# Second expert MLP: the first matrix copied to a fixed place and used as the stationary operand, 39 slots for 40

## The chip, the cores and the metric

One core of a Trainium2 chip. The metric is the device time of one execution in microseconds (us), the median of several executions of the same program. The kernel before has a median of 2769.37 us over 3 runs (2767.53 to 2771.38).

## The reference, cut to what matters

Four blocks run one after the other on 4096 tokens of 256 numbers: a four-layer attention, a small mixture of experts, a gated block, and a second mixture of experts. Only the last is touched. Everything is float32.

```
idx = argmax(softmax(x @ Wr + br));  gates = max of the same softmax        # 8 experts, one per token
xn  = layernorm(x) * ln_g + ln_b
h   = relu(xn @ W1[idx] + b1[idx])         # 256 -> 1024
y   = (h @ W2[idx] + b2[idx]) * gates      # 1024 -> 256
out = x + y
```

## The kernel before, in words

**The stage.** The second mixture is sparse: each token goes through its own expert alone. In `tail`, DVE works out for every token a row of the DRAM tensor `order`, so that the tokens of one expert stand together and each expert begins on a multiple of 128 rows. POOL scatters the rows there (L1332; a row holds the normalized token, the token itself, its gate and its number). A block of 128 rows is a slot. `SLOTS` is 40, and `owner_i` holds the expert of each slot. Then five engines run the same loop over the slots, each with its own `step(n, b, pair)`, called by `slots`: n is the slot, b its parity. Some steps at both ends are written out, the middle is a hardware loop of two steps.

**One slot, engine by engine.**
- SP (`fetch`, L989 to L999) brings two parts of slot n from `order` into double buffers: `in_n` (the normalized tokens, L995) and `in_r` (the rest, L999). The first waits until PE has transposed slot n-2 (`xs_pe`), the second until DVE has finished the result of slot n-2 (`y_dve` at n-1). Both stand in one queue, in program order: in_n of slot n+1 stands behind in_r of slot n.
- PE (`step`, L1124 to L1162), in this order for step n: the up product of slot n (L1141: 4 matmuls of 512 columns, stationary `xn_t`, moving `w1` of the slot's expert, address from a register); the two transposes of the tokens of slot n+1 (L1149); the down product of slot n-1 (L1155: 8 matmuls of 256 columns, stationary `h_t`, moving `w2`); and eight transposes of the hidden rows of slot n (L1162).
- ACT: scales and shifts the transposed tokens into `xn_t` (L1228), and applies bias and ReLU to the transposed hidden values (L1236).
- DVE: copies the up product out of PSUM into `h_rows` for the transposes (two copies, L1553); adds the down bias (L1560), casts the token number (L1563), applies gate and residual (L1565).
- POOL: scatters the result rows to the output (L1348).

The float32 matmul shows in the trace as two pairs of a weight load (PEld) and a matmul (PE); a transpose shows as one pair. All 8 experts' matrices lie in the tile `arena`: four are loaded by SP ahead of the stage, four by POOL after the scatter (L951, L952), while the first slots already run.

```
up = not isinstance(n, int) or 0 <= n < SLOTS
down = not isinstance(n, int) or n > 0
```

Of the kernel before, what the change touches and what calls it, by code (L numbers as in the profile page):

```python
# [22 lines left out]
NT = S // P  # L23
NG = L * NC
F = 4 * E
FC = F // P
NX = 8
# [1 line left out]
MC = D1 // P  # L29
XW = 2 * EH * F  # L30
PAY = 2 * E + 4
SLOTS = NT + NX
I32 = mybir.dt.int32
F32R = mybir.dt.float32r
HW1 = H + 1
# [785 lines left out]
def tail(nc, d, out, x, ident, bank, order, filled):  # L821

    with ExitStack() as ctx:
# [22 lines left out]
        def whole(at, n, pattern, **sizes):  # L846
# [15 lines left out]
        w1 = arena[:, 0:NX * XW].rearrange("p (x w) -> p x w", x=NX)[:, :, 0:EH * F].rearrange("p x (k f) -> p x k f", k=EH)  # L862
        w2 = arena[:, 0:NX * XW].rearrange("p (x w) -> p x w", x=NX)[:, :, EH * F:].rearrange("p x (f n) -> p x f n", f=FC)
# [13 lines left out]
        hid = shared("hid2", FC, CW)  # L877
# [24 lines left out]
        owner_i = ctx.enter_context(nc.sbuf_tensor("owner_i", [1, SLOTS], I32))  # L902
# [3 lines left out]
            logits eb_in zero picked expd mgt_pe mgt_act bias_pe bias_dve ex_pe ex_dve held2  # L906
            pool2 u_pe u_act prod o_pe o_dve ahead ob_done
            w_late w_in b2_in const_in ranks_pe dest_done owners sent n_in0 n_in1 r_in0 r_in1
            xs_pe xs_act hr_pe hr_dve ht_pe ht_act y_pe y_dve out0 out1 held3""".split()
        s = {n: ctx.enter_context(nc.semaphore("f_" + n)) for n in names}  # L910
        by_row = "b (c t p) e -> p (b c) t e"
        x_in = d["L0_attn_x"].rearrange(by_row, p=P, t=CT)
# [4 lines left out]
        rt_lo = ew_lo[:, :, :].rearrange("p k n -> p (k n)")[:, EH * CW:3 * EH * CW].rearrange("p (b k n) -> p b k n", b=2, k=EH)  # L917
        mgt = rt[:, 0, :, :].rearrange("p k n -> p (k n)")
        rt_c = arena[:, EH * S:EH * S + EH * CW].rearrange("p (k n) -> p k n", k=EH)
        h_rows = hid[:, 0:2, :].rearrange("p f n -> p (f n)")  # L920
        h_t = hid[:, 2:4, :].rearrange("p f n -> p (f n)").rearrange("p (f n) -> p f n", f=FC)
        xn_t = hid[:, 4, 0:EH * P].rearrange("p (k n) -> p k n", k=EH)
        y_b = hid[:, 5, 0:E]
# [8 lines left out]
        def after(eng, what, value):  # L932

            if not isinstance(value, int) or value > 0:
                eng.wait_ge(what, value)

        def slots(eng, step):

            for n in range(-1, 4):
                step(n, n % 2, n // 2)  # L940
            with eng.Fori(2, SLOTS // 2 - 1) as pair:
                for b in range(2):
                    step(2 * pair + b, b, pair)
            for n in range(SLOTS - 2, SLOTS + 1):
                step(n, n % 2, n // 2)

        block = ctx.enter_context(nc.Block())
# [7 lines left out]
        def _(sp):  # L955
# [32 lines left out]
                sp.wait_ge(s["w_in"], 32 * (e + 1))  # L988
            sp.dma_start(b2, d["L1_ffn_b2"].rearrange("x e -> (x e)").partition_broadcast(P)).then_inc(s["b2_in"], 16)  # L989

            def fetch(n, b, first):
                if not first:
                    sp.wait_ge(s["xs_pe"], n - 1)
                    sp.sem_inc(s["held3"], 1)
                sp.dma_start(in_n[b], order[bass.ds(P * n, P), 0:E]).then_inc(s[f"n_in{b}"], 16)  # L995
                if not first:
                    sp.wait_ge(s["y_dve"], n - 1)
                    sp.sem_inc(s["held3"], 1)
                sp.dma_start(in_r[b], order[bass.ds(P * n, P), E:PAY]).then_inc(s[f"r_in{b}"], 16)  # L999

            sp.wait_ge(s["sent"], 16 * NT)
            fetch(0, 0, True)
            fetch(1, 1, True)
            with sp.Fori(1, SLOTS // 2) as pair:
                for b in range(2):
                    fetch(2 * pair + b, b, False)

        @block.tensor
        def _(pe):
# [113 lines left out]
            def expert(n):  # L1123
                return pe.value_load(owner_i[0:1, bass.ds(n, 1)], min_val=0, max_val=NX - 1)  # L1124

            def step(n, b, pair):


                up = not isinstance(n, int) or 0 <= n < SLOTS
                down = not isinstance(n, int) or n > 0  # L1130
                if up:
                    e = expert(n)
                if down:
                    e_down = expert(n - 1)
                if up:
                    after(pe, s["xs_act"], n + 1)
                    after(pe, s["w_in"], 32 * (e + 1))
                    after(pe, s["hr_dve"], n)
                    for q in range(2):
                        for k in range(EH):  # L1140
                            mm = pe.matmul(bank[1 + q][:, :], xn_t[:, k, :],  # L1141
                                           w1[:, bass.ds(e, 1), k, 512 * q:512 * q + 512].rearrange("p x f -> p (x f)"),
                                           start=(k == 0), stop=(k == EH - 1))
                    mm.then_inc(s["hr_pe"], 1)
                if not isinstance(n, int) or n + 1 < SLOTS:
                    after(pe, s[f"n_in{1 - b}"], 16 * (pair + (b + 1)))
                    after(pe, s["xs_act"], n + 1)
                    for k in range(EH):
                        mm = pe.transpose(bank[0][:, k * P:(k + 1) * P], in_n[1 - b][:, k * P:(k + 1) * P], ident[:, :])  # L1149
                    mm.then_inc(s["xs_pe"], 1)  # L1150
                if down:
                    after(pe, s["ht_act"], n)
                    after(pe, s["y_dve"], n - 1)
                    for f in range(FC):
                        mm = pe.matmul(bank[5][:, 0:E], h_t[:, f, :], w2[:, bass.ds(e_down, 1), f, :].rearrange("p x n -> p (x n)"),  # L1155
                                       start=(f == 0), stop=(f == FC - 1))
                    mm.then_inc(s["y_pe"], 1)
                if up:
                    after(pe, s["hr_dve"], n + 1)
                    after(pe, s["ht_act"], n)  # L1160
                    for f in range(FC):
                        mm = pe.transpose(bank[3 + f // 4][:, (f % 4) * P:(f % 4 + 1) * P], h_rows[:, f * P:(f + 1) * P], ident[:, :])  # L1162
                    mm.then_inc(s["ht_pe"], 1)

            pe.wait_ge(s["owners"], 1)
            slots(pe, step)
# [2 lines left out]
        def _(act):  # L1169
# [53 lines left out]
            def step(n, b, pair):  # L1223
                if not isinstance(n, int) or n + 1 < SLOTS:
                    after(act, s["xs_pe"], n + 2)
                    after(act, s["hr_pe"], n + 1)
                    for k in range(EH):
                        ins = nc.scalar.activation(xn_t[:, k, :], bank[0][:, k * P:(k + 1) * P], ACT.Identity,  # L1228
                                                   bias=lng[:, 1, k:k + 1], scale=lng[:, 0, k:k + 1])
                    ins.then_inc(s["xs_act"], 1)  # L1230
                if not isinstance(n, int) or 0 <= n < SLOTS:
                    e = act.value_load(owner_i[0:1, bass.ds(n, 1)], min_val=0, max_val=NX - 1)
                    after(act, s["ht_pe"], n + 1)
                    after(act, s["y_pe"], n)
                    for f in range(FC):
                        ins = nc.scalar.activation(h_t[:, f, :], bank[3 + f // 4][:, (f % 4) * P:(f % 4 + 1) * P], ACT.Relu,  # L1236
                                                   bias=b1[:, bass.ds(e, 1), f])
                    ins.then_inc(s["ht_act"], 1)

# [5 lines left out]
        def _(pool):  # L1245
            k = s["pool2"]
# [103 lines left out]

            slots(pool, step)
            for b in range(2):
                pool.wait_ge(s[f"out{b}"], 16 * (SLOTS // 2))

        @block.vector
        def _(dve):
# [189 lines left out]
            V.tensor_copy(dest_i[:, :], dest[:, :]).then_inc(s["dest_done"], 1)  # L1546

            def step(n, b, pair):
                if not isinstance(n, int) or 0 <= n < SLOTS:
                    after(dve, s["hr_pe"], n + 1)  # L1550
                    after(dve, s["ht_pe"], n)
                    for q in range(2):
                        ins = V.tensor_copy(h_rows[:, 512 * q:512 * q + 512], bank[1 + q][:, :])  # L1553
                    ins.then_inc(s["hr_dve"], 1)
                if isinstance(n, int) and not 0 < n <= SLOTS:
                    return
                e = dve.value_load(owner_i[0:1, bass.ds(n - 1, 1)], min_val=0, max_val=NX - 1)
                b = 1 - b
                after(dve, s["y_pe"], n)
                V.tensor_tensor(y_b, bank[5][:, 0:E], b2[:, bass.ds(e, 1), :].rearrange("p x e -> p (x e)"), ALU.add)  # L1560
# [4 lines left out]
                V.scalar_tensor_tensor(out=res[b], in0=y_b, scalar=in_r[b][:, E:E + 1], in1=in_r[b][:, 0:E],  # L1565
                                       op0=ALU.mult, op1=ALU.add).then_inc(s["y_dve"], 1)

            dve.wait_ge(s["b2_in"], 16)
# [47 lines left out]
```

## Time and profile before

| | |
|---|---|
| median of 3 runs | 2769.37 us |
| the profiled execution | 2771.24 us |
| its span in the trace | 2769.5 us |
| TensorE busy over the span | 85% |
| first fetch of the slots until the end of the span | 2406.2 to 2769.5 us |

The span is what the trace covers; the execution's own time is 1.7 us longer. Times in the rows below count from the span's start. A row of the timeline gives start, duration, engine, line, operation, what it writes and reads, how many were merged, and in brackets how long the engine was idle before it and for whom it waited.

### The profile page before, as it was taken

The page shows a single profiled execution, that of the slowest core. Times are in us where ns is not written, and L with a number is a line of the kernel's source. Part 1 is how long each engine was busy: PE and PEld are TensorE (multiplying, and loading weights), DVE is VectorE, ACT ScalarE, POOL GpSimd, SP SyncE. Part 2 cuts the span into 40 slices and gives each one's busy share as a digit, 9 for nine tenths or more (in the row PEclk, how much of TensorE's full clock was granted, in tenths as well). Part 3 has the DMA queues.
Part 4 walks back from the last instruction along what each step waited for, and adds up shares of the span by engine and source line. Part 5 has one row for each costly group of instructions (what it writes and reads, how often), then busy time and mean ns, then how long its engine had stood idle before and what let it go on. Part 6 is the DMA issues. An engine that isn't in the chain of part 4 may idle for free. (4 is left out here: it accounts for less than half of the span.)

```text
span 2769.5 us, 29472 instructions
## 1 busy us (share of the span) xinstructions
PE 2365.1 (85%) x9260; PEld 1688.8 (61%) x9261; DVE 1683.4 (61%) x2667; ACT 1170.7 (42%) x2005; POOL 1404.3 (51%) x1023
## 2 busy tenths in 40 slices
PE   4568989989989998998998998868998997199997
PEld 3245656656656666656665665767776776066665
DVE  3787787777777777777778778353776442122222
ACT  4455565555555555555555553221001331033332
POOL 2866766765776765775766776150222221511111
PEclk9779999999999999999999999966999997599999
DMA  5211211221211221111121111040001000631110
GB/s 168 65 50 39 69 44 53 69 69 46 69 39 58 69 69 46 54 53 50 54 61 38 38 46 38 0 119 0 1 1 61 1 1 31 226 110 47 49 44 26
DMA packets 106414, 150.42 MB, mean 54 GB/s; under 512 B 30076, under 2 KB 64048, under 8 KB 105520
## 3 DMA queue, kind: packets, MB, share of 16 engines
q1 hardware_dynamic: 99632, 127.80, 15.4%
q0 software_dynamic: 6656, 21.05, 2.1%
q8 instruction: 66, 1.08, 0.2%
q14 instruction: 60, 0.49, 0.1%
HBM read 83.46 MB, written 26.62 MB: 40 GB/s over the span
## 5 line engine op out<-in xcount | busy, mean ns | idle before, releaser
L745 DVE TENSOR_TENSOR double<-double,tu 128x1024 f32<-128x1024 f32 x320 | 393.4, 1229 | 212.1 <-POOL tu L577 197.9
L341 PE MATMUL bank<-xt,at_w 128*128 128x512 f32 x768 | 385.7, 635 | 78.8 <-DVE cosv L671 72.6
L418 PE MATMUL bank<-mp_w,hid 128*128 128x256 f32 x2048 | 452.4, 379 | 0.0
L418 PEld LDWEIGHTS bank<-mp_w,hid 128*128 128x128 f32 x2048 | 388.9, 190 | 53.5
L466 ACT ACTIVATE cosv<-bank,bt 128x512 f32<-128x512 f32 x192 | 131.2, 683 | 472.6 <-PE bank L341 451.9
L341 PEld LDWEIGHTS bank<-xt,at_w 128*128 128x128 f32 x768 | 142.9, 199 | 284.1 <-DVE cosv L671 157.6
L568 POOL TENSOR_SCALAR var_eps<-mv 128x4 f32<-128x4 f32 x72 | 17.2, 239 | 486.7 <-DVE mv L661 484.0
L529 ACT ACTIVATE hid<-bank,fcb 128x512 f32<-128x512 f32 x256 | 176.3, 690 | 146.6 <-PE bank L401 145.5
L399 PE MATMUL bank<-xt_hi,fc_hi 128*128 128x512 f32 x512 | 215.8, 421 | 18.8 <-DVE cosv L671 16.1
L401 PE MATMUL bank<-xt_hi,fc_lo 128*128 128x512 f32 x512 | 201.1, 393 | 0.0
L400 PE MATMUL bank<-xt_lo,fc_hi 128*128 128x512 f32 x512 | 200.9, 392 | 0.0
L1348 POOL DMA_INDIRECT out<-rows,toki x40 | 39.0, 975 | 284.2 <-DVE rows L1565 268.6
L1258 POOL TENSOR_SCALAR ve<-mv 128x4 f32<-128x4 f32 x24 | 9.8, 408 | 339.2 <-DVE mv L1366 339.1
L686 DVE TENSOR_TENSOR x<-x,bank 128x512 f32<-128x512 f32 x128 | 84.6, 682 | 158.7 <-PE bank L418 155.1
L671 DVE SCALAR_TENSOR_TENSOR cosv<-bank,cosv 128x512 f32<-128x512 f32 x192 | 130.9, 682 | 66.1 <-ACT bank L470 66.0
L1553 DVE COPY hid<-double 128x512 f32<-128x512 f32 x80 | 51.5, 686 | 179.9 <-PE double L1141 179.9
L1155 PE MATMUL bank<-arena,hid 128*128 x640 | 149.8, 388 | 2.5 <-ACT hid L1236 2.5
L1141 PE MATMUL double<-arena,hid 128*128 x320 | 147.1, 603 | 1.7 <-ACT hid L1228 1.2
L365 PE MATMUL bank<-brow,sel 128*128 128x512 f32 x128 | 70.0, 547 | 78.4 <-DVE ham L694 53.5
L470 ACT ACTIVATE bank<-cosv,magic 128x512 f32<-128x512 f32 x192 | 132.9, 692 | 6.2
L399 PEld LDWEIGHTS bank<-xt_hi,fc_hi 128*128 128x128 f32 x512 | 96.5, 189 | 59.7 <-DVE cosv L671 28.6
L481 ACT ACTIVATE xn<-x,nb,rs 128x256 f32<-128x256 f32 x256 | 132.1, 587 | 1.1 <-POOL nb L574 1.1
(223 smaller groups left out, 5234.8 us busy)
## 6 DMA issues: line engine op xcount, KB each, us to landing
rol<-ring SPq DMA_DIRECT2D x96, 448.0 KB, 3.4
filt<-c_filter SPq DMA_DIRECT2D x32, 512.0 KB, 4.0
order<-c_fill SPq DMA_DIRECT2D x40, 258.0 KB, 3.1
arena<-L_ffn_W SPq DMA_DIRECT2D x8, 1024.0 KB, 6.2
arena<-L_ffn_W POOLq DMA_DIRECT2D x8, 1024.0 KB, 7.7
rol<-ring SPq DMA_DIRECT2D x192, 32.0 KB, 3.0
rows<-order SPq DMA_DIRECT2D x40, 130.0 KB, 2.1
rows<-order SPq DMA_DIRECT2D x40, 128.0 KB, 2.2
```

The source lines that it names most:

```text
L341: mm = pe.matmul(C[i % 2], at_w[:, k, j, P * e:P * e + P], xt1[:, k, :], start=(k == 0), stop=(k == EH - 1))
L399: pe.matmul(C[f % 2], hi, xt2_hi[:, k, :], start=(k == 0), stop=False)
L400: pe.matmul(C[f % 2], hi, xt2_lo[:, k, :], start=False, stop=False)
L401: mm = pe.matmul(C[f % 2], lo, xt2_hi[:, k, :], start=False, stop=(k == EH - 1))
L418: mm = pe.matmul(D[b][:, t * E:(t + 1) * E], hid[:, f, at:at + P], mp_w[:, f, :], start=False, stop=(t == 1 and f == FC - 1))
L466: A(to, C[i % 2], ACT.Identity, scale=TURN, bias=bt[:, l, i:i + 1])
L470: A(C[i % 2], to, ACT.Identity, bias=magic[:, 0:1]).then_inc(s["w_act"], 1)
L481: ins = A(to(t), xc[:, g % NC, t, :], ACT.Identity, scale=rs[i][:, t:t + 1], bias=nb[i][:, t:t + 1])
L529: A(hid[:, f, :], C[f % 2], ACT.Gelu, bias=fcb[:, f:f + 1]).then_inc(s["gelu"], 1)
L745: V.tensor_tensor(o, i0, i1, f).then_inc(s["ham_step"], 1)
L1141: mm = pe.matmul(bank[1 + q][:, :], xn_t[:, k, :], w1[:, bass.ds(e, 1), k, 512 * q:512 * q + 512].rearrange("p x f -> p (x f)"), start=(k ...
L1155: mm = pe.matmul(bank[5][:, 0:E], h_t[:, f, :], w2[:, bass.ds(e_down, 1), f, :].rearrange("p x n -> p (x n)"), start=(f == 0), stop=(f == ...
```

## The change: what it does

- The up product changes its roles. For each of the 8 blocks of 128 hidden values, and each half of the 256 inputs, W1's 128x128 block is the stationary operand and `xn_t` (128 tokens) the moving one: 16 matmuls of 128 columns in place of 4 of 512. The hidden values come out with the hidden index on the partitions, so the eight transposes (L1162) and DVE's two copies (L1553) go.
- DVE copies the whole W1 of the next slot's expert (128x2048) to one of two fixed places in the tile `x`, which is dead by then. A stationary operand so needs no address from a register.
- `xn_t`, `h_t`, `y_b` and their PSUM banks become double. ACT's ReLU waits for each half of the up product apart.
- In PE's step the transposes of slot n+1 now stand ahead of the up product of slot n, and the down product of slot n-1 is the last thing in a step.
- SP's fetches are written out for all slots; their waits are the same two.
- `SLOTS` is 39: 32 full blocks and at most 7 more.

```diff
-SLOTS = NT + NX
+SLOTS = NT + NX - 1
...
-            with eng.Fori(2, SLOTS // 2 - 1) as pair:
+            with eng.Fori(2, SLOTS // 2) as pair:
...
-            for n in range(SLOTS - 2, SLOTS + 1):
+            for n in range(SLOTS // 2 * 2, SLOTS + 1):
...
-            def fetch(n, b, first):
-                if not first:
-                    sp.wait_ge(s["xs_pe"], n - 1)
-                    sp.sem_inc(s["held3"], 1)
-                sp.dma_start(in_n[b], order[bass.ds(P * n, P), 0:E]).then_inc(s[f"n_in{b}"], 16)
-                if not first:
-                    sp.wait_ge(s["y_dve"], n - 1)
-                    sp.sem_inc(s["held3"], 1)
-                sp.dma_start(in_r[b], order[bass.ds(P * n, P), E:PAY]).then_inc(s[f"r_in{b}"], 16)
+            def fetch(n):
+                b = n % 2
+                after(sp, s["xs_pe"], n - 1)
+                sp.dma_start(in_n[b], order[P * n:P * n + P, 0:E]).then_inc(s[f"n_in{b}"], 16)
+                after(sp, s["y_dve"], n - 1)
+                sp.dma_start(in_r[b], order[P * n:P * n + P, E:PAY]).then_inc(s[f"r_in{b}"], 16)
...
+                if not isinstance(n, int) or n + 1 < SLOTS:
+                    after(pe, s[f"n_in{1 - b}"], 16 * (pair + (b + 1)))
+                    after(pe, s["xs_act"], n)
+                    for k in range(EH):
+                        mm = pe.transpose(xs_bank[1 - b][:, k * P:(k + 1) * P], in_n[1 - b][:, k * P:(k + 1) * P], ident[:, :])
+                    mm.then_inc(s["xs_pe"], 1)
                 if up:
                     after(pe, s["xs_act"], n + 1)
-                    after(pe, s["w_in"], 32 * (e + 1))
-                    after(pe, s["hr_dve"], n)
-                    for q in range(2):
+                    after(pe, s["w1_dve"], n + 1)
+                    after(pe, s["ht_act"], n - 1)
+                    for f in range(FC):
                         for k in range(EH):
-                            mm = pe.matmul(bank[1 + q][:, :], xn_t[:, k, :],
-                                           w1[:, bass.ds(e, 1), k, 512 * q:512 * q + 512].rearrange("p x f -> p (x f)"),
-                                           start=(k == 0), stop=(k == EH - 1))
-                    mm.then_inc(s["hr_pe"], 1)
+                            mm = pe.matmul(h_bank[b][f // 4][:, (f % 4) * P:(f % 4 + 1) * P],
+                                           w1_here[b][:, k, f * P:(f + 1) * P],
+                                           xn_t[b][:, k, :], start=(k == 0), stop=(k == EH - 1))
+                        if f == 3:
+                            mm.then_inc(s["ha_pe"], 1)
+                    mm.then_inc(s["hb_pe"], 1)
...
-                if up:
-                    after(pe, s["hr_dve"], n + 1)
-                    after(pe, s["ht_act"], n)
-                    for f in range(FC):
-                        mm = pe.transpose(bank[3 + f // 4][:, (f % 4) * P:(f % 4 + 1) * P], h_rows[:, f * P:(f + 1) * P], ident[:, :])
-                    mm.then_inc(s["ht_pe"], 1)
...
             def step(n, b, pair):
-                if not isinstance(n, int) or 0 <= n < SLOTS:
-                    after(dve, s["hr_pe"], n + 1)
-                    after(dve, s["ht_pe"], n)
-                    for q in range(2):
-                        ins = V.tensor_copy(h_rows[:, 512 * q:512 * q + 512], bank[1 + q][:, :])
-                    ins.then_inc(s["hr_dve"], 1)
+                if not isinstance(n, int) or n + 1 < SLOTS:
+                    e_next = dve.value_load(owner_i[0:1, bass.ds(n + 1, 1)], min_val=0, max_val=NX - 1)
+                    after(dve, s["w_in"], 32 * (e_next + 1))
+                    after(dve, s["hb_pe"], n)
+                    V.tensor_copy(w1_here[1 - b], w1[:, bass.ds(e_next, 1), :, :].rearrange("p x k f -> p (x k) f")).then_inc(s["w1_dve"], 1)
```

How the instructions stand. On PE, in the loop's first step before, from the last matmul of the up product to the first of the down product (L1141 up, L1149 transposes of the next slot, L1155 down; ISA is a register instruction):

```order
L1141 MATMUL double<-arena,hid 128x512
L935 ISA
L1149 MATMUL double<-ident,rows 128x128 [waits f_xs_act,f_n_in1]
L1149 MATMUL double<-ident,rows 128x128
L1155 ISA [waits f_y_dve,f_ht_act]
L1155 MATMUL bank<-arena,hid 128x256
```

The same step in the changed kernel, from its start (L1134 transposes of the next slot, L1142 up, L1152 down); the row ahead of the first one shown is the last down matmul of the step before:

```order
L1121 TENSOR_LOAD owner_i
L1121 ISA x2
L938 ISA
L1134 MATMUL bank<-ident,rows 128x128 [waits f_xs_act,f_n_in1]
L1134 MATMUL bank<-ident,rows 128x128
L938 REGISTER_ALU
L1142 MATMUL double<-hid,x 128x128 [waits f_ht_act,f_w1_dve,f_xs_act]
L1142 MATMUL double<-hid,x 128x128 x15
L938 REGISTER_ALU [waits f_ht_act]
L1152 ISA [waits f_y_dve]
L1152 MATMUL bank<-arena,hid 128x256
```

The transposes, which wait for in_n of the next slot (`f_n_in1`), have moved from between up and down to the head of the step, directly behind the down product of the step before.

On SP, one step of the loop before (L995 fetches in_n, L999 in_r):

```order
L995 ISA [waits f_xs_pe]
L995 DMA rows<-order 128x256
L999 ISA [waits f_y_dve]
L999 DMA rows<-order 128x260
L1004 REGISTER_ALU
L1004 COMPARE_AND_BRANCH
```

And the head of the fetches in the changed kernel (L997 fetches in_n, L999 in_r), after which the last two rows repeat until the last slot:

```order
L999 DMA rows<-order 128x260
L997 DMA rows<-order 128x256
L999 DMA rows<-order 128x260
L997 DMA rows<-order 128x256 [waits f_xs_pe]
L999 DMA rows<-order 128x260 [waits f_y_dve]
```

The order of the two fetches and what each waits for is as before; the register and branch instructions are gone.

## Rows read from the trace of the kernel before

**Rows 1.** The page: TensorE's busy time and its granted clock in 40 slices.

```profile
PE 2365.1 (85%) x9260; PEld 1688.8 (61%) x9261; DVE 1683.4 (61%) x2667; ACT 1170.7 (42%) x2005; POOL 1404.3 (51%) x1023
PEclk9779999999999999999999999966999997599999
```

**Rows 2.** Busy time by stretch, the slot loop: stretch, length, engines, granted clock, DMA.

```profile
2450.00:2500.00 50.00, 49.37 (x208) 33.24 (x207) 13.54 (x30) 17.90 (x60) 5.83 (x6) 1.00 0.16 45
```

**Rows 3.** Groups of instructions, 2300 to 2770 us: busy, mean ns, idle before.

```profile
L1155 PE MATMUL bank<-arena,hid 128*128 x640 | 149.8, 388 | 2.5 <-ACT hid L1236 2.5
L1141 PE MATMUL double<-arena,hid 128*128 x320 | 147.1, 603 | 1.7 <-ACT hid L1228 1.2 <-issue 0.6
...
L1553 DVE COPY hid<-double 128x512 f32<-128x512 f32 x80 | 51.5, 686 | 179.9 <-PE double L1141 179.9
...
L1162 PEld LDWEIGHTS bank<-ident,hid 128*128 128x128 f32 x160 | 18.7, 141 | 0.0
L1149 PE MATMUL double<-ident,rows 128*128 128x128 f32 x80 | 17.5, 301 | 64.1 <-DMA rows<-order 63.4
```

**Rows 4.** The timeline of one slot in the loop, from the down product's end on.

```profile
2608.19 0.42 DVE L1560 TENSOR_TENSOR hid<-bank,rt 128x256 f32<-128x256 f32 x1 [2.68 <-PE bank L1155]
...
2608.75 0.48 DVE L1565 SCALAR_TENSOR_TENSOR rows<-hid,rows 128x256 f32<-128x256 f32 x1
...
2609.46 0.33 SPq L999 DMA_DIRECT2D rows<-order  x1
...
2610.39 0.33 SPq L995 DMA_DIRECT2D rows<-order  x1
...
2612.56 0.44 PE L1149 MATMUL double<-ident,rows 128*128 128x128 f32 x2 [0.21 <-DMA rows<-order]
...
2612.83 3.66 PE L1155 MATMUL bank<-arena,hid 128*128 x16
```

**Rows 5.** The chain of waits at the same place: start, us, what.

```profile
2610.39 2.12 DMA rows<-order
```

**Rows 6.** The timeline at the head of the stage: SP's fetches without waits, the first up product.

```profile
2406.55 0.43 SPq L999 DMA_DIRECT2D rows<-order  x1
2407.03 0.43 SPq L995 DMA_DIRECT2D rows<-order  x1
...
2410.25 6.68 PE L1141 MATMUL double<-arena,hid 128*128 x8 [1.17 <-ACT hid L1228]
```

**Rows 7.** Weight loads of short matmuls: timeline (8 columns, transposes), and L1026 by line.

```profile
2208.42 1.86 PEld L1026 LDWEIGHTS bank<-rw,arena 128*128 128x128 f32 x16 [1.41 <-ACT arena L1175]
...
2342.91 3.48 PEld L1026 LDWEIGHTS bank<-rw,arena 128*128 128x128 f32 x16 [1.64 <-ACT arena L1175]
...
2616.66 0.47 PEld L1162 LDWEIGHTS bank<-ident,hid 128*128 128x128 f32 x4
...
L1026 PEld LDWEIGHTS bank<-rw,arena x128: 186/192/338, 2208.4 to 2346.1; 128*128 128x128 f32 x128
```

**Rows 8.** The two longer pauses of PE in the loop, timeline; then busy time around one.

```profile
2436.12 0.44 PE L1149 MATMUL double<-ident,rows 128*128 128x128 f32 x2 [4.41 <-DMA rows<-order]
2436.39 5.35 PE L1155 MATMUL bank<-arena,hid 128*128 x16
...
2752.89 5.40 PE L1155 MATMUL bank<-arena,hid 128*128 x16 [2.47 <-ACT hid L1236]
...
2432.00:2436.00 4.00, 0.00 (x0) 0.00 (x0) 1.04 (x2) 0.00 (x0) 0.00 (x0) 1.00 0.87 301
...
2438.00:2439.00 1.00, 1.00 (x4) 0.82 (x3) 0.00 (x0) 0.00 (x0) 0.05 (x1) 0.50 0.60 123
```

**Rows 9.** The timeline of SP ahead of the first of these pauses.

```profile
2429.46 0.33 SPq L995 DMA_DIRECT2D rows<-order  x1
```

**Rows 10.** The last slot in the timeline: DVE's bias, and POOL's last scatter.

```profile
2758.44 0.42 DVE L1560 TENSOR_TENSOR hid<-bank,rt 128x256 f32<-128x256 f32 x1 [7.54 <-PE bank L1155]
...
2760.28 0.97 POOL L1348 DMA_INDIRECT out<-rows,toki  x1 [7.61 <-DVE rows L1565]
```

More of the change, by code:

```diff
@@ L908, in tail @@
             w_late w_in b2_in const_in ranks_pe dest_done owners sent n_in0 n_in1 r_in0 r_in1
-            xs_pe xs_act hr_pe hr_dve ht_pe ht_act y_pe y_dve out0 out1 held3""".split()
+            xs_pe xs_act ha_pe hb_pe w1_dve ht_act y_pe y_dve out0 out1 held3""".split()
         s = {n: ctx.enter_context(nc.semaphore("f_" + n)) for n in names}
@@ L919, in tail @@
         rt_c = arena[:, EH * S:EH * S + EH * CW].rearrange("p (k n) -> p k n", k=EH)
[L920 to L923, printed above, removed]
+        h_t = [hid[:, 2 * b:2 * b + 2, :].rearrange("p f n -> p (f n)").rearrange("p (f n) -> p f n", f=FC) for b in range(2)]
+        xn_t = [hid[:, 4, E * b:E * b + E].rearrange("p (k n) -> p k n", k=EH) for b in range(2)]
+        y_b = [hid[:, 5, E * b:E * b + E] for b in range(2)]
+        xs_bank = [bank[0], bank[7]]
+        w1_here = [x[:, 8 * b:8 * b + 8, :].rearrange("p t e -> p (t e)").rearrange("p (k f) -> p k f", k=EH) for b in range(2)]
+        h_bank = [(bank[1], bank[2]), (bank[3], bank[4])]
+        y_bank = [bank[5], bank[6]]
         ge = hid[:, 6, 0:SLOTS * NX].rearrange("p (n x) -> p n x", x=NX)
@@ L989, in _ @@
             sp.dma_start(b2, d["L1_ffn_b2"].rearrange("x e -> (x e)").partition_broadcast(P)).then_inc(s["b2_in"], 16)
-            def fetch(n, b, first):
-                if not first:
-                    sp.wait_ge(s["xs_pe"], n - 1)
-                    sp.sem_inc(s["held3"], 1)
-                sp.dma_start(in_n[b], order[bass.ds(P * n, P), 0:E]).then_inc(s[f"n_in{b}"], 16)
-                if not first:
-                    sp.wait_ge(s["y_dve"], n - 1)
-                    sp.sem_inc(s["held3"], 1)
-                sp.dma_start(in_r[b], order[bass.ds(P * n, P), E:PAY]).then_inc(s[f"r_in{b}"], 16)
-            sp.wait_ge(s["sent"], 16 * NT)
[L1002 to L1006, printed above, removed]
+            def fetch(n):
[4 more added lines that the diff above has]
+                sp.dma_start(in_r[b], order[P * n:P * n + P, E:PAY]).then_inc(s[f"r_in{b}"], 16)
+            sp.wait_ge(s["sent"], 16 * NT)
+            for n in range(SLOTS):
+                fetch(n)
         @block.tensor
@@ L1130, in step @@
                 down = not isinstance(n, int) or n > 0
-                if up:
-                    e = expert(n)
                 if down:
                     e_down = expert(n - 1)
+                if not isinstance(n, int) or n + 1 < SLOTS:
[4 more added lines that the diff above has]
+                    mm.then_inc(s["xs_pe"], 1)
@@ L1144, in step @@
-                    mm.then_inc(s["hr_pe"], 1)
[L1145 to L1150, printed above, removed]
+                            mm = pe.matmul(h_bank[b][f // 4][:, (f % 4) * P:(f % 4 + 1) * P],
+                                           w1_here[b][:, k, f * P:(f + 1) * P],
+                                           xn_t[b][:, k, :], start=(k == 0), stop=(k == EH - 1))
@@ L1151, in step @@
+                        if f == 3:
+                            mm.then_inc(s["ha_pe"], 1)
+                    mm.then_inc(s["hb_pe"], 1)
                 if down:
                     after(pe, s["ht_act"], n)
-                    after(pe, s["y_dve"], n - 1)
+                    after(pe, s["y_dve"], n - 2)
                     for f in range(FC):
-                        mm = pe.matmul(bank[5][:, 0:E], h_t[:, f, :], w2[:, bass.ds(e_down, 1), f, :].rearrange("p x n -> p (x n)"),
+                        mm = pe.matmul(y_bank[1 - b][:, 0:E], h_t[1 - b][:, f, :],
+                                       w2[:, bass.ds(e_down, 1), f, :].rearrange("p x n -> p (x n)"),
@@ L1156, in step @@
                                        start=(f == 0), stop=(f == FC - 1))
                     mm.then_inc(s["y_pe"], 1)
-                if up:
-                    after(pe, s["hr_dve"], n + 1)
-                    after(pe, s["ht_act"], n)
-                    for f in range(FC):
-                        mm = pe.transpose(bank[3 + f // 4][:, (f % 4) * P:(f % 4 + 1) * P], h_rows[:, f * P:(f + 1) * P], ident[:, :])
-                    mm.then_inc(s["ht_pe"], 1)
             pe.wait_ge(s["owners"], 1)
@@ L1225, in step @@
                     after(act, s["xs_pe"], n + 2)
-                    after(act, s["hr_pe"], n + 1)
+                    after(act, s["hb_pe"], n)
                     for k in range(EH):
-                        ins = nc.scalar.activation(xn_t[:, k, :], bank[0][:, k * P:(k + 1) * P], ACT.Identity,
+                        ins = nc.scalar.activation(xn_t[1 - b][:, k, :], xs_bank[1 - b][:, k * P:(k + 1) * P], ACT.Identity,
                                                    bias=lng[:, 1, k:k + 1], scale=lng[:, 0, k:k + 1])
@@ L1232, in step @@
                     e = act.value_load(owner_i[0:1, bass.ds(n, 1)], min_val=0, max_val=NX - 1)
-                    after(act, s["ht_pe"], n + 1)
-                    after(act, s["y_pe"], n)
+                    after(act, s["y_pe"], n - 1)
                     for f in range(FC):
-                        ins = nc.scalar.activation(h_t[:, f, :], bank[3 + f // 4][:, (f % 4) * P:(f % 4 + 1) * P], ACT.Relu,
+                        if f % 4 == 0:
+                            after(act, s["hb_pe" if f else "ha_pe"], n + 1)
+                        ins = nc.scalar.activation(h_t[b][:, f, :], h_bank[b][f // 4][:, (f % 4) * P:(f % 4 + 1) * P], ACT.Relu,
                                                    bias=b1[:, bass.ds(e, 1), f])
@@ L1352, in _ @@
             for b in range(2):
-                pool.wait_ge(s[f"out{b}"], 16 * (SLOTS // 2))
+                pool.wait_ge(s[f"out{b}"], 16 * ((SLOTS + 1 - b) // 2))
         @block.vector
@@ L1559, in step @@
                 after(dve, s["y_pe"], n)
-                V.tensor_tensor(y_b, bank[5][:, 0:E], b2[:, bass.ds(e, 1), :].rearrange("p x e -> p (x e)"), ALU.add)
+                V.tensor_tensor(y_b[b], y_bank[b][:, 0:E], b2[:, bass.ds(e, 1), :].rearrange("p x e -> p (x e)"), ALU.add)
                 after(dve, s[f"r_in{b}"], 16 * (pair + (1 - b)))
@@ L1564, in step @@
                 dve.drain()
-                V.scalar_tensor_tensor(out=res[b], in0=y_b, scalar=in_r[b][:, E:E + 1], in1=in_r[b][:, 0:E],
+                V.scalar_tensor_tensor(out=res[b], in0=y_b[b], scalar=in_r[b][:, E:E + 1], in1=in_r[b][:, 0:E],
                                        op0=ALU.mult, op1=ALU.add).then_inc(s["y_dve"], 1)
```

## The prediction, made before the changed kernel ran

> **What bounds the kernel now.** First the page: TensorE is busy 85% of the span at a clock that is mostly full [rows 1]. Only the last stage is touched, so I read that one, by stretches: in the slot loop PE is busy 49.4 of 50 us at granted clock 1.00, while DVE is busy under 14 us and ACT under 18 [rows 2]. Each slot makes 34 PE records (8 up, 2 and 8 transposes, 16 down), so 208 in 50 us are 6.1 slots, or 8.2 us a slot. PE bounds the loop, and the groups name its parts: 16 down records, 8 up records, the transposes [rows 3]. The same view shows a second thing, small so far: PE's only real wait is that of the token transposes L1149 for the DMA `rows<-order`, which carries in_n [rows 3].
>
> The timeline of one slot shows how that wait comes about. The down product of the slot before ended at about 2608.05. DVE's bias starts at 2608.19, its last operation ends at 2608.75 + 0.48 = 2609.23, SP issues in_r at 2609.46 and, behind it, in_n at 2610.39; PE's transposes begin at 2612.56 [rows 4], right when the 2.12 us DMA has landed [rows 5]. So from the end of a down product to tokens that PE can transpose is a chain of 4.5 us. Before, PE has about 4.6 us of other work in it (the hidden transposes and the next up product), and the chain is just covered.
>
> **The change, part by part.**
>
> *Removed.* Eight hidden transposes a slot. Four weight loads of them take 0.47 us [rows 7], so eight take about 1 us of PE. DVE's two copies of 0.686 us [rows 3] go too; they lay beside PE's work. One slot of 40 goes: 8.2 us before.
>
> *The up product.* From 8 records to 32 pairs of load and matmul. At 256 columns 16 pairs take 3.66 us, the last matmul's own length 0.39 from the groups [rows 3, 4]: (3.66 - 0.39) / 15 = 0.218 us a pair, so the streaming of 128 columns is half, 0.109. The load sets a floor: with only 8 columns to stream, 16 loads take 1.86 us, one of them 0.19, so (1.86 - 0.19) / 15 = 0.111 us each [rows 7]. Transposes have the same 128 columns and go at (0.47 - 0.14) / 3 = 0.11, with 0.14 the length of one load [rows 3, 7]. The bounds are 0.111 (load wholly beside streaming) and 0.22 (one after the other). At 256 columns the load is hidden wholly, so I take a value next to the lower end, 0.12: 32 x 0.12 = 3.84 us. That is no gain on the 3.4 to 3.6 us of the old up product. By the Trainium skill, TensorE: Matmul & The Clock Gate, section Back-to-back issue gap, a sustained stream of 128-column pairs goes at about 81 ns each; that would be 2.6 us a slot, and about 47 us less in all than my sum, but the 8-column loads of this trace, at 0.111, are already slower than it.
>
> *The copy of W1.* No row has this shape. Four times the PSUM copy of 512 columns, 4 x 0.686 = 2.7 us [rows 3], is an upper bound, zero the lower. It costs nothing within these bounds: step n-1 of DVE copies for slot n right after the result of slot n-3, when the up product of slot n-2 has been done for long, and PE needs it a whole step later. Its cover is DVE's idle time, over 36 of 50 us [rows 2]; without cover it would put up to 2.7 us into every slot.
>
> *ACT.* Its ReLU of slot n-1 starts at the half of the up product and has the down product of slot n-2 (3.66 us) to finish in. Nothing.
>
> *The moved transposes.* This decides. They now stand at the head of the step, directly behind the down product, and wait for in_n of slot n+1. SP has this fetch queued behind in_r of slot n, which still waits for `y_dve` at n-1, the result of slot n-2, whose down product has just ended. The whole chain thus lies open in every step, and the up product, ready, is queued behind the waiting transposes. Its length: 2608.05 to SP's in_r, 1.41; to in_n without register instructions as at the stage's head, 2407.03 - 2406.55 = 0.48 [rows 6], I take 0.45; to the transposes 2612.56 - 2610.39 = 2.17 [rows 4]. Sum 4.05 us of idle PE a slot. Bounds 3.9 to 4.5 (the chain as it stands).
>
> *The clock.* PE has not had such pauses in the loop but twice. After 4.41 us the next 16 down records took 5.35 us, after 2.47 us 5.40, in place of 3.66; the granted clock went from 1.00 to 0.50 [rows 4, 8], its lower level of 1.2 GHz. Both times this cost 1.7 us. I take 1.7 for every slot; bounds 0 and twice that.
>
> *Sum.* A step is 4.05 + 0.27 (transposes, 2612.83 - 2612.56) + 3.84 + 3.66 + 1.7 = 13.5 us, against 8.2. The first stall is in step 2 (in_n of slot 3 is the first behind a waiting in_r), the last in step 37: 36 of them. Head: up of slot 0 starts at 2410.25 at the low clock [rows 6]; 16 loads at that clock took 3.48 us, 0.21 each [rows 7], so it takes 7 us, to 2417.2. Step 1: 7.8, to 2425.0. Then 36 x 13.5 = 486, to 2911. Two steps without stall: 7.5 and 3.5, to 2922. The tail from the last down product to the end of the span, 2769.5 - 2758.3 = 11.2 [rows 10], to 2933. While POOL loads the late experts a fetch takes longer: 2436.12 - 2429.46 = 6.7 us, 4.5 more than usual [rows 8, 9]; I add 5 for it. Span 2938. The execution is 1.7 us longer, and the median of the runs lies 1.9 below the profiled execution: **2938 us**, 6% slower.
>
> **The rivals.**
>
> *The fetch is in time, and the kernel gets faster (chance 0.04, with 0.02 more for no change).* If something lets in_n go out before the down product ends, a step is PE's own work, 0.27 + 3.84 + 3.66 = 7.8 us: 36 x 5.7 = 205 less, about 2733, 1.3% faster. For it: PE's work a slot does shrink, and a slot goes. Against it: SP's queue and both waits are unchanged, and the fetch is already late now, when it has a head start of an up product. The sign turns when pause and clock together are under 1.0 us a step: (2938 - 2769) / 36 = 4.7 less than 13.5 is 8.8.
>
> *The clock holds (0.10).* The pauses come every step and the clock might stay at 1.00: 36 x 1.7 = 61 less, 2877. Against it stand both pauses of the loop.
>
> *The clock stays down for longer (0.12), or always (0.04).* Twice 1.7 a step gives 2999. If PE never gets back to 2.4 GHz, its 7.8 us a step become about 15.5, a step 19.6: 36 x 6.1 = 220 more, 3158. For it: short matmuls as in the routing part run at 0.21 a load [rows 7]; against it: in the loop the clock came back within 5.4 us [rows 8].
>
> *Loads and streaming one after the other (0.12).* Then a pair takes 0.22, the up product 3.1 us more, 38 times: 118 more, 3056. For it: nothing at 128 columns is in the trace but transposes. Against it: the wholly hidden loads at 256. By the Trainium skill, TensorE: Matmul & The Clock Gate, Part 3, section The mechanism, a load overlaps matmuls in flight only where the row groups differ, and here each uses all rows; by that rule this rival would be the forecast, near 3056, but the pairs of 256 columns, all rows too, hide their loads in this trace.
>
> **How the numbers follow.** My forecast (one slow stretch a step, pairs near 0.12) has 0.56, about 2915 to 2960 with its bounds. The likeliest is 2938. The range from 2870 to 3065 takes in the holding clock, the longer slow stretch and the serial loads, and leaves out the faster case, the clock always down, and mixtures of two bad cases. 0.2% is about what a measurement of this kernel can tell from no change. Slower 0.94, faster 0.04, same 0.02.
>
> **What would show it right or wrong.** In the changed profile the token transposes should have some 4 us of idle time before them, released by the DMA `rows<-order`, in about 36 slots, some 150 us in all; the granted clock of the loop should be near 0.85, not 1.00; the step 13 to 14 us; the chain of waits should run down product, DVE, SP, DMA, transposes, up, down; the copy of W1 should release nobody; 32 up pairs should take 3.6 to 4.2 us at full clock. The prediction is wrong if PE waits for W1's copy, or for nothing, or if the up product's pairs are nearer 0.2 us at full clock.

## The result

The changed kernel takes 2928.99 us, the median of 4 runs (2925.94 to 2931.89), against 2769.95 us for the kernel before (4 runs, one more than above): a ratio of 1.0575, 95% interval 1.0557 to 1.0593. It is 5.7% slower. The forecast was 2938 us.

The changed kernel's page, the rows that answer to [rows 1]:

```profile
PE 2384.4 (82%) x9850; PEld 1789.3 (61%) x9851; DVE 1685.2 (58%) x2623; ACT 1170.8 (40%) x1995; POOL 1422.4 (49%) x1022
PEclk9779999999999999999999999579989858888878
```

TensorE's busy share has fallen by three points, and the clock in the last fifth is mostly an 8 where it was mostly a 9. By stretches in the slot loop (the columns are those of [rows 2]):

```profile
2500.00:2550.00 50.00, 35.67 (x200) 32.62 (x200) 8.07 (x16) 12.35 (x40) 5.20 (x5) 0.86 0.09 25
2700.00:2750.00 50.00, 34.59 (x185) 31.54 (x184) 8.79 (x16) 11.54 (x38) 6.22 (x4) 0.81 0.10 29
```

PE is busy 35 of 50 us where it was 49.4, at a mean clock of 0.81 to 0.86. No other engine has come near a bound: DVE's share has gone down too. Who waited for whom in the stage, in us, times, and the longest:

```profile
PE double L1134 <- DMA rows<-order: 124.9, 19, 55.5
...
PE bank L1134 <- DMA rows<-order: 75.9, 19, 6.9
```

The 55.5 us are the wait for the first slot. The other 37 waits for in_n sum to 145.3 us. The kernel before had the same kind of wait, but only 9 us of it apart from the first [rows 3]. The groups of the changed stage:

```profile
L1142 PE MATMUL double<-hid,x 128*128 128x128 f32 x944 | 165.5, 355 | 0.0
...
L1152 PE MATMUL bank<-arena,hid 128*128 x624 | 141.0, 379 | 0.0
...
L1546 DVE COPY x<-arena 128x2048 f32 x39 | 47.8, 1228 | 80.5 <-PE double L1142 47.7 <-issue 32.8
```

PE has no idle time before the up product (its other group, with `bank` in place of `double`, has none either): neither W1's copy nor ACT ever released it late. The copy takes 1.23 us. One step in the timeline, which answers to [rows 4]:

```profile
2613.33 0.42 DVE L1552 TENSOR_TENSOR hid<-bank,rt 128x256 f32<-128x256 f32 x1 [10.16 <-PE bank L1152]
...
2613.89 0.48 DVE L1557 SCALAR_TENSOR_TENSOR rows<-hid,rows 128x256 f32<-128x256 f32 x1
2614.40 0.32 SPq L999 DMA_DIRECT2D rows<-order  x1
2614.76 0.43 SPq L997 DMA_DIRECT2D rows<-order  x1
...
2616.96 0.44 PE L1134 MATMUL bank<-ident,rows 128*128 128x128 f32 x2 [3.78 <-DMA rows<-order]
...
2617.24 5.37 PE L1142 MATMUL double<-hid,x 128*128 128x128 f32 x32
...
2622.44 3.62 PE L1152 MATMUL bank<-arena,hid 128*128 x16
```

The down product ends, DVE finishes the result, SP sends in_r and then in_n, and PE stands for 3.78 us until in_n has landed. The chain of waits repeats exactly this: down product, DVE, SP L999, the DMA (2.15 to 2.25 us), transposes, up product.

The starts of DVE's bias in the timeline give the length of each step. After the first, which ran beside a weight load and took 16.65 us, the 35 steps with a pause come in three lengths: 6 of some 11.3 us, 12 of 12.9 and 17 of 13.8, 13.06 on average; the kernel before took 8.34. PE's rows show what tells the three apart (two steps in a row, then one more, with the start of its successor):

```profile
2449.46 0.44 PE L1134 MATMUL double<-ident,rows 128*128 128x128 f32 x2 [3.80 <-DMA rows<-order]
2449.73 1.95 PE L1142 MATMUL double<-hid,x 128*128 128x128 f32 x16
2451.52 1.95 PE L1142 MATMUL bank<-hid,x 128*128 128x128 f32 x16
2453.31 3.62 PE L1152 MATMUL bank<-arena,hid 128*128 x16
2460.77 0.44 PE L1134 MATMUL bank<-ident,rows 128*128 128x128 f32 x2 [3.85 <-DMA rows<-order]
2461.05 5.37 PE L1142 MATMUL double<-hid,x 128*128 128x128 f32 x32
2466.25 3.62 PE L1152 MATMUL bank<-arena,hid 128*128 x16
...
2814.39 0.69 PE L1134 MATMUL double<-ident,rows 128*128 128x128 f32 x2 [3.85 <-DMA rows<-order]
2814.87 3.62 PE L1142 MATMUL double<-hid,x 128*128 128x128 f32 x16
2818.28 2.58 PE L1142 MATMUL bank<-hid,x 128*128 128x128 f32 x16
2820.69 3.62 PE L1152 MATMUL bank<-arena,hid 128*128 x16
2828.12 0.69 PE L1134 MATMUL bank<-ident,rows 128*128 128x128 f32 x2 [3.81 <-DMA rows<-order]
```

The pause and the down product are the same in all three. The up product takes 3.6, 5.2 or 5.8 us, and in the third the transposes are slow as well. Through the whole quick step, with the pauses ahead of it and behind it, the granted clock was 1.00. In the slow one it was 0.50 at 2816 and at 2818 us, and 1.00 at 2820:

```profile
2441.00:2461.00 20.00, 12.36 (x79) 10.83 (x79) 4.39 (x8) 4.60 (x16) 4.45 (x4) 1.00 0.44 144
...
2816.00:2817.00 1.00, 1.00 (x6) 1.00 (x6) 0.00 (x0) 0.00 (x0) 0.00 (x0) 0.50 0.00 0
2818.00:2819.00 1.00, 1.00 (x7) 1.00 (x6) 0.00 (x0) 0.32 (x2) 0.00 (x0) 0.50 0.00 0
2820.00:2821.00 1.00, 1.00 (x10) 0.97 (x9) 0.00 (x0) 0.01 (x1) 0.00 (x0) 1.00 0.00 0
```

So the same pause costs nothing more in 6 steps, because the clock did not fall there at all, 1.6 us in 12 and some 2.4 us in 17, where the slow stretch lasted longer and took in the transposes too; the mean is 13.06 - 11.32 = 1.74. Why equal pauses are answered so differently is not shown by any run here.

### The profile page after: what moved, and what is told of

It is laid out like the page before. It is cut to its first block and busy times, and to the rows that moved or that the text cites. A ratio compares the mean times of both kernels' runs of the same rounds, so it can differ in the third digit from the quotient of the medians.

```text
span 2924.2 us, 30102 instructions
## 1 busy us (share of the span) xinstructions
PE 2384.4 (82%) x9850; PEld 1789.3 (61%) x9851; DVE 1685.2 (58%) x2623; ACT 1170.8 (40%) x1995; POOL 1422.4 (49%) x1022
## 5 line engine op out<-in xcount | busy, mean ns | idle before, releaser
L1341 POOL DMA_INDIRECT out<-rows,toki x39 | 58.4, 1498 | 416.2 <-DVE rows L1557 402.0
L1552 DVE TENSOR_TENSOR hid<-bank,rt 128x256 f32<-128x256 f32 x39 | 16.6, 424 | 381.0 <-PE bank L1152 381.0
L1142 PE MATMUL double<-hid,x 128*128 128x128 f32 x944 | 165.5, 355 | 0.0
L1142 PEld LDWEIGHTS double<-hid,x 128*128 128x128 f32 x944 | 162.7, 271 | 0.1
L1152 PE MATMUL bank<-arena,hid 128*128 x624 | 141.0, 379 | 0.0
L357 PE MATMUL bank<-ham,heads 128*128 128x512 f32 x256 | 124.1, 630 | 11.4 <-DVE xt_lo L679 11.4
```

Of the source, the lines that this page charges most:

```text
L1142: mm = pe.matmul(h_bank[b][f // 4][:, (f % 4) * P:(f % 4 + 1) * P], w1_here[b][:, k, f * P:(f + 1) * P], xn_t[b][:, k, :], start=(k == 0), ...
L1152: mm = pe.matmul(y_bank[1 - b][:, 0:E], h_t[1 - b][:, f, :], w2[:, bass.ds(e_down, 1), f, :].rearrange("p x n -> p (x n)"), start=(f == 0) ...
```

## The experiments

The theory: the change leaves in_n's fetch open in every step, because PE's transposes now stand directly behind the down product and SP's queue holds in_n behind a wait for that product's result; the pause then brings the clock down. The rivals: the new up product or W1's copy costs the time, and the wait is only where it shows; the fetch is slow in itself; the slow clock comes from the short matmuls, not from the pauses. A part of the program that no kernel here touched, all ahead of the stage, ends between 2400.3 and 2411.8 us in the twelve traces, so the stage's own length, from SP's first fetch to the end of the span, is given beside the time: 363.3 us before, 515.3 us changed.

### The fetch of in_n ahead of in_r

```diff
-            for n in range(SLOTS):
-                fetch(n)
+            fetch_n(0)
+            for n in range(SLOTS):
+                fetch_n(n + 1)
+                fetch_r(n)
```

> The changed kernel, with one edit on SP's queue: in_n of slot n+1 is issued ahead of in_r of slot n, so that it no longer stands behind the wait for the result of slot n-2. Theory (the open fetch chain of 3.8 us, and the slow clock of 1.65 us that it brings, are the whole loss): PE's own work is left, 0.28 + 3.56 + 3.6 = 7.45 us a step against 12.9; 36 x 5.45 = 196 us less than 2929, near 2733, granted clock 1.00 in the loop, idle before the token transposes near 0. Rival (another wait of the change, W1's copy or ACT's ReLU, stands right behind): the step stays above 8.2 us and the time above 2760. Rival (the fetch is slow in itself, not late): the time hardly moves from 2929.

Measured: 2714.17 us, a ratio to the kernel before of 0.9792 (0.9775 to 0.9808); the stage takes 308.4 us. PE in the loop:

```profile
2604.31 3.74 PE L1146 MATMUL double<-hid,x 128*128 128x128 f32 x32
...
2607.88 3.62 PE L1156 MATMUL bank<-arena,hid 128*128 x16
...
2611.34 0.38 PE L1138 MATMUL double<-ident,rows 128*128 128x128 f32 x2
...
2611.56 1.95 PE L1146 MATMUL double<-hid,x 128*128 128x128 f32 x16
```

A step is 2611.56 - 2604.31 = 7.25 us with no pause, at clock 1.00. Swapping two DMAs in one queue takes 215 us off and turns 5.7% slower into 2.1% faster. It falls even below the 2733 forecast, mostly since a step without a pause is 7.25, not 7.45, and a step of the change cost 13.06 - 7.25 = 5.8 us more than that, not 5.45. Both rivals fall: in the loop nothing stands right behind the wait (two early steps, of 12.0 and 10.9 us, are taken up below), and the fetch is not slow in itself.

### The transposes back between up and down

```diff
-                if not isinstance(n, int) or n + 1 < SLOTS:
-                    (wait for in_n, two transposes)
                 if up:
                     (the up product)
+                if not isinstance(n, int) or n + 1 < SLOTS:
+                    (wait for in_n, two transposes)
```

> The changed kernel, with the token transposes put back between the up and the down product; SP's queue as in the change. Theory: the chain from the down product's end (3.83 us) now runs beside the up product (3.56 us at full clock), so a step is 3.83 + 0.28 + 3.6 = 7.7 us, 36 x 5.2 = 187 less than 2929, near 2742, with some 0.3 us idle a step and a clock of 1.00. Rival (the role change of the up product costs more than the place of the transposes): the time stays above 2800.

Measured: 2735.59 us, ratio 0.9877 (0.9860 to 0.9893), stage 329.8 us. Steps take 7.6 to 8.1 us, 7.76 on average, at clock 1.00, but for one of 17.8 beside a weight load:

```profile
2604.47 0.44 PE L1146 MATMUL bank<-ident,rows 128*128 128x128 f32 x2 [0.26 <-DMA rows<-order]
```

As forecast, to 6 us: the fetch chain is as long as ever, but the up product covers all of it but 0.3 us.

### 39 slots alone

```diff
-SLOTS = NT + NX
+SLOTS = NT + NX - 1
```

> The kernel before, with 39 slots and nothing else changed. Both theories: one slot of 8.2 us less, near 2762; if the last slot was hidden, no change from 2770.

Measured: 2759.84 us, ratio 0.9958 (0.9942 to 0.9975), stage 353.4 us, 9.9 less than before. That is the one slot, at 8.34 us, and little else.

### The transposes at the head, in the kernel before

```diff
                 if up:
+                    (wait for in_n of slot n+1, two transposes: moved here, ahead of the up product)
                     after(pe, s["xs_act"], n + 1)
```

> The kernel before, with the two token transposes moved to the head of PE's step and nothing else changed (up product, hidden transposes, 40 slots as before). Theory (the place of the transposes makes the loss): the chain of 4.5 us has only the hidden transposes of 1.0 us over it, 3.5 us lie open, the clock takes 1.7 more, a slot is 8.2 + 3.5 + 1.7 = 13.4 less what was idle before, some 13.1; 37 x 4.9 = 181 more than 2770, near 2950. Rival (the loss comes from the up product's new form or W1's copy): no change, 2770 to 2785.

Measured: 2964.31 us, ratio 1.0695 (1.0677 to 1.0713), stage 558.1 us. The old up product, with the hidden transposes, shows the same picture:

```profile
2611.46 0.44 PE L1139 MATMUL double<-ident,rows 128*128 128x128 f32 x2 [3.79 <-DMA rows<-order]
...
2611.80 5.37 PE L1147 MATMUL double<-arena,hid 128*128 x8
```

It stands for 3.79 or 3.32 us a slot (two parities of SP's loop), and 8 up records of 3.60 us take 5.37. The move alone, with no other part of the change, makes the kernel slower than the whole change does.

### PE kept busy in the pause

```diff
+                if not isinstance(n, int) or 2 <= n < SLOTS - 1:
+                    after(pe, s["xs_act"], n)
+                    for _ in range(7):
+                        pe.matmul(xs_bank[1 - b][:, 0:E], ident[:, :], b2[:, 0, :], start=True, stop=True)
                 if not isinstance(n, int) or n + 1 < SLOTS:
                     after(pe, s[f"n_in{1 - b}"], 16 * (pair + (b + 1)))
```

PE also waits once, ahead of the stage, for the constant operand `b2`.

> The changed kernel, with 7 matmuls of 256 columns of constant operands (their result is overwritten unused) ahead of PE's wait for in_n in steps 2 to 37, so that PE works for about 3.05 of the 3.8 us of the pause. The fetch chain is as long as before. Theory (pauses bring the clock down, at 1.65 us a step): the clock stays at 1.00 in the loop, a step is 12.9 - 1.65 = 11.25 us, 36 x 1.65 = 59 less, near 2870. Rival (the slow stretch comes from something else, such as the 128-column matmuls): the clock still falls, the time stays at 2929 or rises.

Measured: 2862.64 us, ratio 1.0342 (1.0324 to 1.0361), 66 us below the changed kernel; stage 456.2 us.

```profile
2602.41 3.19 PE L1133 MATMUL double<-rt,ident 128*128 128x256 f32 x14
2606.40 0.44 PE L1138 MATMUL double<-ident,rows 128*128 128x128 f32 x2 [0.80 <-DMA rows<-order]
2606.68 1.95 PE L1146 MATMUL double<-hid,x 128*128 128x128 f32 x16
```

```profile
2450.00:2850.00 400.00, 372.09 (x2269) 332.66 (x2268) 76.74 (x142) 109.00 (x355) 55.16 (x36) 1.00 0.11 33
```

The clock is 1.00 over 400 us of the loop, and steps take 11.2 to 11.5 us, the length of the changed kernel's six quick ones; one step beside a weight load, where PE still stood for 6.0 us, took 19.0, and the clock fell behind it. Useless work made the kernel faster. The 128-column matmuls are there as before, so they do not bring the clock down; the pause does. This parts the two shares of a step's loss: the clock 1.74 us, the pause itself 3.8.

### SP's fetches in a loop

The `fetch` and `Fori` of the kernel before on SP in the changed kernel, the last slot written out.

> The changed kernel, with SP's fetches in the hardware loop of the kernel before (the last slot written out). Theory (SP's instructions lie in the open chain): in the kernel before SP sent in_r 0.23 us after DVE's end and in_n 0.6 or 0.93 us later, in the changed one 0.03 and 0.36; that is 0.4 to 0.8 us more in each of 36 steps, 15 to 28 us, so 2944 to 2957. Rival (the chain is not what PE waits for): 2929.

Measured: 2941.41 us, ratio 1.0632 (1.0613 to 1.0652), 12 above the changed kernel; stage 533.4 us, 18 above. SP's two parities:

```profile
2602.39 0.33 SPq L1002 DMA_DIRECT2D rows<-order  x1
2603.32 0.33 SPq L998 DMA_DIRECT2D rows<-order  x1
```

```profile
2605.40 0.69 PE L1141 MATMUL double<-ident,rows 128*128 128x128 f32 x2 [4.44 <-DMA rows<-order]
```

PE stands for 4.3 or 4.4 us in place of 3.8. The medians are 3 us short of the expected range; the stage lengths lie in it. So SP's register and branch instructions cost 0.5 to 0.6 us a step once SP is in the chain.

### The old up product with the fetch in time

The kernel before with 39 slots and the fetch order of the first experiment.

> The kernel before with 39 slots and with the fetch order of e1 (in_n of the next slot ahead of in_r, written out). Shows what the new up product is worth when the fetch is in time in both forms. Theory (PE's work alone is left): the old form has 8.0 us of PE work a slot, the new one 7.25 in e1; from e3's 2760 the idle time before the token transposes goes (9 us, with 2 of slow clock), near 2749, so 35 us above e1. Rival (most of e1's gain over the kernel before is the fetch order): near 2714.

Measured: 2740.06 us, ratio 0.9898 (0.9880 to 0.9916), stage 338.2 us. All slots but one early one and the last two take 7.98 or 7.99 us:

```profile
2601.81 3.60 PE L1139 MATMUL double<-arena,hid 128*128 x8
2605.24 0.38 PE L1147 MATMUL double<-ident,rows 128*128 128x128 f32 x2
...
2608.92 0.60 PE L1160 MATMUL double<-ident,hid 128*128 128x128 f32 x4
...
2609.79 3.60 PE L1139 MATMUL double<-arena,hid 128*128 x8
```

The time is 9 us below what the theory said: I had read the gain off the idle time of [rows 3], 9 us, but the kernel before alternated between 8.1 and 8.5 us a slot, and this comes to 7.98. So in the kernel before too the fetch, by its order and by SP's loop, cost 20 us (2759.84 - 2740.06; 15 by the stages, 353.4 - 338.2). The new form is then 26 us better (2740.06 - 2714.17; 30 by the stages), 0.73 us a slot. From start to start, the eight hidden transposes that are gone took 2609.79 - 2608.92 = 0.87 us, and the new up product takes 3.57 us where the old one took 2605.24 - 2601.81 = 3.43: 32 pairs of 128 columns are 0.14 us slower than 8 records of 512.

### W1's copy made twice

```diff
+                    V.tensor_copy(w1_here[1 - b], (the same source))
+                    dve.drain()
                     V.tensor_copy(w1_here[1 - b], w1[:, bass.ds(e_next, 1), :, :].rearrange("p x k f -> p (x k) f")).then_inc(s["w1_dve"], 1)
```

> e1 with DVE's copy of W1 made twice (1.23 us more of DVE work a slot, and a drain). Theory (the copy is hidden by DVE's idle time even in the fast form): 2714 within 3 us. Rival (the copy, or what it does to POOL's scatter beside it, is on the path): 39 x 1.23 = 48 more, near 2760.

Measured: 2713.95 us, ratio 0.9809 (0.9792 to 0.9827), stage 307.9 us: no change, though DVE made 45 us more of copies. Its groups:

```profile
L1550 DVE COPY x<-arena 128x2048 f32 x37 | 45.4, 1227 | 70.9 <-PE double L1146 43.2 <-issue 27.7
L1552 DVE COPY x<-arena 128x2048 f32 x37 | 45.4, 1227 | 2.7
```

### Both places of the transposes, with the fetch in time

The first and the second experiment together.

> e1 and e2 together: in_n of the next slot fetched ahead of in_r, and the token transposes between up and down. Theory (with the fetch in time, the place of the transposes is worth nothing): as e1, 2714 within 5 us, and about 20 below e2, whose steps still wait 0.3 us. Rival (transposes at the head disturb PE even when their data is there): faster than e1 by more than 5 us.

Measured: 2720.75 us, ratio 0.9831 (0.9815 to 0.9848), 6.6 above the first experiment, where 5 was allowed. The stage takes 307.6 us against 308.4, and the steps the same 7.25 us; the whole difference is in the part ahead of the stage, which ended 7.0 us later in this trace (2411.28 against 2404.30). Why that part varies so between programs that share it stays open. Where the transposes stand is worth nothing once the fetch is in time.

### POOL's scatters between the late weight loads

The first experiment still had one pause, of 5.7 us, as DVE waited for result scatters that POOL held behind four weight loads.

```diff
-            for e in range(NX // 2, NX):
-                load(pool, e, "w_late")
-                pool.wait_ge(s["w_late"], 32 * (e - NX // 2 + 1))
-                pool.sem_inc(s["w_in"], 32)
+            load(pool, NX // 2, "w_late")
...
+            for n in range(1, 4):
+                step(n, n % 2, n // 2)
+                pool.wait_ge(s["w_late"], 32 * n)
+                pool.sem_inc(s["w_in"], 32)
+                load(pool, NX // 2 + n, "w_late")
```

> e1, and POOL now sends the result scatters of the first three slots between its four late weight loads instead of behind all of them. In e1 two steps took 12.0 and 10.9 us in place of 7.25, as DVE waited for these scatters (PE's one pause of 5.7 us in the loop). Theory (POOL's queue holds them back): these 8.4 us go, near 2706, and the idle time before the token transposes in the loop is near 0. Rival (the loads' traffic itself delays the fetches at that place): no gain, 2714; the first part of the program can move either by some 3 us.

Measured: 2712.37 us (2707.72 to 2715.75), ratio 0.9782 (0.9766 to 0.9798). The pause of 5.7 us is gone and the stage is 6.2 us shorter, 302.2. The rival is true in part: one of the fetches, in_n beside the last weight load, took 7.8 us to land and left PE a wait of 1.7, so two steps still took 7.7 and 9.2 us. The time does not show it: it is 1.8 us less, within the spread of this kernel's runs and 6 above the 2706 expected; in this trace the stage began 7.5 us later. It is the best kernel of the study, 2.2% faster than the kernel before, though by the time alone it can't be told from the first experiment.

## Why the prediction was right, point by point

The forecast was 2938 us and the mechanism the one it named; the experiments on the fetch and on the place of the transposes show it from both sides. Its steps:

| a step of the changed kernel, us | forecast | measured |
|---|---|---|
| pause for in_n | 4.05 | 3.8 |
| token transposes | 0.27 | 0.28 |
| up product at full clock | 3.84 | 3.57 |
| down product | 3.66 | 3.62 |
| slow clock | 1.7 | 0, 1.6 or 2.4; mean 1.74 |
| sum | 13.5 | 13.06 |
| the one step beside a weight load | 18.5 | 16.65 |

- *The pause* came out 0.25 shorter than forecast, just under its bounds of 3.9 to 4.5: SP, without its loop's register instructions, sends in_r 0.03 us after DVE's end, where the forecast kept the 0.23 of [rows 4], and in_n 0.36 behind it, not 0.45.
- *The pair of load and streaming* takes 0.112 us, not the 0.12 that was taken: 3.57 / 32, next to the lower bound of the range. Load and streaming of 128 columns lie beside each other. The Trainium skill, TensorE: Matmul & The Clock Gate, Part 3, section The mechanism, says in one of its lines that a load overlaps matmuls in flight only where the row groups differ; by that line they would come one after the other here, as all use the same rows, and the up product would have taken some 7 us. The trace, with 3.57, disagrees.
- *The slow clock* had the right mean and the wrong form: not one price for every pause but three. That the mean of the three comes within 0.04 of the 1.7 taken from two single pauses is luck. The Trainium skill, TensorE: Matmul & The Clock Gate, section HAM oscillation — how this bites in real kernels, tells of a kernel in which every DMA wait brought the clock down; here 29 of 35 equal pauses did.
- *The base* was too low: 8.2 us a slot came from counting PE records in a stretch, and some records are missing from a trace. The spacing of DVE's bias gives 8.34. It entered no term but the comparison.
- *The head* missed one thing: with the transposes of slot 1 ahead of the up product of slot 0, that product waits for the second fetch too, 3.8 us; the product itself then took 5.7 us, not 7, which gave part of it back. From the first fetch to the end of the first down product it took 20.1 us, not 18.8.
- *W1's copy and ACT* cost nothing, as argued. The copy's 1.23 us lies between the bounds of 0 and 2.7. By the Trainium skill, VectorE: DVE Perf Modes, section Mode 2×_2P, a float32 copy within SBUF makes two elements a cycle, an estimate of 1.07 us for 2048; the row is 0.16 above it.
- *The end*, from the last down product on, took 11.0 us, forecast 11.2.

From the span of 2938 these leave: 35 x 0.44 = 15 less for the steps, 1.9 for the step beside the load, 0.7 for the last steps and the tail, and 1.3 more for the head and 2.7 for the later begin: 2924, the span measured.

The rivals were settled too. With the clock held, by useless work in the pause, the changed kernel takes 2863 us, where 2877 was forecast; twice the price of a slow stretch, 3.4 us, was not seen, but 17 of 35 steps went part of the way, 2.4 us for 1.7; serial loads and streaming do not occur; and the faster side, forecast near 2733 if the fetch were in time, is 2714 when it is put in time.

## What to carry to other kernels

When a load or a product is moved to the head of a step, follow the data it waits for back through the queue that fetches it, including what stands ahead of it in that queue and what that waits for. Here one fetch was queued behind another's wait for the last thing of the step before, and two swapped lines were worth 215 us. A pause on TensorE must be priced with the clock behind it: here 3.8 us of waiting cost another 1.7 on average. A slow result may hide a good change: the new up product is worth 26 us as soon as it is fed. The gain comes from the transposes that it makes needless, for the product itself is a little slower.

## What the runs showed of the hardware that was not expected

- Equal pauses of 3.8 us did not bring the clock down equally: in 6 of 35 steps it stayed at 1.00, in 12 the slow stretch cost 1.6 us and in 17 some 2.4.
- POOL's scatter takes longer while DVE copies within SBUF: 0.97 us each in the loop of the kernel before, 1.38 or 1.73 in turn beside one copy of W1 (1.50 on average over the stage), 1.38 or 2.42 beside two (1.79 on average). In the first experiment the two scatters with no copy beside them took 1.04 and 1.01. In the loop nobody waited for it. The mean of the group, in the first experiment and in the one with two copies:

```profile
L1345 POOL DMA_INDIRECT out<-rows,toki x39 | 58.4, 1498 | 210.6 <-DVE rows L1561 196.2 <-DMA arena<-L_ffn_W 7.9 <-issue 6.6
```

```profile
L1345 POOL DMA_INDIRECT out<-rows,toki x39 | 70.0, 1794 | 198.3 <-DVE rows L1563 183.9 <-DMA arena<-L_ffn_W 7.8 <-issue 6.6
```
